# A two-layer decoder: the first attention in 24 units with tiled products, and the quantised mixing on whole numbers

### What does this kernel compute?

```python
# attention of layer 0: B, T = 2, 256; H, Hkv, dh = 32, 8, 16; G = 4
Q = apply_rope((X @ Wq).reshape(Bs, Ts, H, dh))
K = apply_rope((X @ Wk).reshape(Bs, Ts, Hkv, dh))
V = (X @ Wv).reshape(Bs, Ts, Hkv, dh)
scores = jnp.einsum('bkgtd,bksd->bkgts', Qh, Kh) / jnp.sqrt(jnp.float32(dh))
scores = jnp.where(causal[None, None, None], scores, -jnp.inf)
attn = jax.nn.softmax(scores, axis=-1)
out = jnp.einsum('bkgts,bksd->bkgtd', attn, Vh)
...
return out @ Wo
# mixing of layer 0: x1 the normalised stream, x2 the context, scales and zero points given
def fake_quant(x, scale, zp):
    q = jnp.clip(jnp.round(x / s + z), QMIN, QMAX)     # 0 to 255
    return (q - z) * s
return jnp.matmul(fake_quant(x1, ...), fake_quant(x2, ...))
```

### Which lines change?

- The attention goes in 24 units, three to a pair of key/value heads: one with the first 128 queries of both (8 heads by 128 keys), and one for each with the second 128 queries (4 heads by 256 keys). Each unit uses two score banks, and units alternate between two pairs of banks.
- A score product takes 64 rows of the array (partitions 0 to 63 or 64 to 127); the keys are packed once, with the same content in both halves, and need two of six transposes a tile where they needed four of eight.
- A value product takes 32 columns of the array, with the values padded to 32 columns instead of 128; the two heads of a pair lie in different column groups.
- The weights aren't divided. The reciprocals of the sums are taken once a batch, spread by GpSimd and TensorE, and VectorE multiplies the output by them.
- Weights out of PSUM: VectorE copies five banks of a pair, ScalarE one (before, four and two for the same heads).
- GpSimd makes Vz before the split of Wo, and quantises the context instead of VectorE, in three steps instead of four, to whole numbers from -128 to 127 held exactly; the low part of the context isn't made, and the mixing takes two products for each block instead of three.
- The stream is quantised in three steps instead of four; the zero point of the stream goes in with the copy out of PSUM, that of the context as a term on the row sums that ScalarE adds to the stream, and the scales with the addition of the product.

The diff, cut to its core; of the removed lines only a few are shown, the removed functions are those of the kernel before:

```diff
+HEADS0 = (0, 2, 4, 6, 1, 3, 5, 7)
+ACT_TURNS = (0, 2, 4, 5)
+DVE_TURNS = (1, 3)
...
         Wqkvl = at("Wqkvl", [P, KC, QKV0], F32R, r.end - size([P, KC, QKV0], F32))
...
+        r = region(STAGE0_END)
+        P0 = r("P0", [P, 3, 8, P])
+        RBC = r("RBC", [P, 2, D])
+        OTf = r("OTf", [P, 2, D])
...
-            v.tensor_tensor(turned(stage, t, 1), PS[t].rearrange("p (k n) -> p k n", k=KC),
-                            turned(stage, t, 0).bitcast(F32), ALU.subtract).then_inc(xt_lo, 1)
+            if stage == LNQ:
+                v.scalar_tensor_tensor(out=turned(stage, t, 1),
+                                       in0=PS[t].rearrange("p (k n) -> p k n", k=KC),
+                                       scalar=mix[:, 0:1], in1=turned(stage, t, 0).bitcast(F32),
+                                       op0=ALU.add, op1=ALU.subtract).then_inc(xt_lo, 1)
...
+            pool.wait_ge(pj_raw, 2 * NT)
+            pool.memset(Vz[:, :, :, :], 0.0).then_inc(vz, 1)
+            pool.wait_ge(vz, 1)
+            for t in range(NT):
+                v0 = (H0 + KV0) * DH0
+                values = QKV[:, t, v0:QKV0].rearrange("p (k two d) -> p k two d", two=2, d=DH0)
+                slots = Vz[:, t, :, :].rearrange("p (k two) (s d) -> p k two s d", two=2, d=DH0)
+                for i in range(2):
+                    pool.tensor_scalar(slots[:, :, i, i, :], values[:, :, i, :], 1.0, 1.0, ALU.mult,
+                                       ALU.mult).then_inc(vz, 1)
             pool.wait_ge(ld_wo0, 16)
             pool.wait_ge(cb, 5)
...
+            pool.wait_ge(ld_ctx, 16)
+            pool.wait_ge(cb, 7)
+            for i in range(3):
+                for b in range(2):
+                    raw, out = [x[:, b, :, :].rearrange("p k n -> p (k n)") for x in (C2raw, C2h)]
+                    if i == 0:
+                        pool.tensor_scalar(raw, raw, rquant[:, 2:3], quant[:, 3:4], ALU.mult, ALU.add)\
+                            .then_inc(c2_q, 1)
+                    elif i == 1:
+                        pool.wait_ge(c2_q, b + 1)
+                        pool.tensor_scalar(raw, raw, MAGIC, MAGIC, ALU.add, ALU.max).then_inc(c2_q, 1)
+                    else:
+                        pool.wait_ge(c2_q, b + 3)
+                        pool.tensor_scalar(out, raw, MAGIC + 255.0, -(MAGIC + 128.0), ALU.min, ALU.add)\
+                            .then_inc(c2_q, 1)
+            for b in range(2):
+                pool.wait_ge(l0_rec, b + 1)
+                if b:
+                    pool.wait_ge(rb_done, 2)
...
+                for i in ACT_TURNS:
+                    n = 6 * t + i
+                    act.wait_ge(kq_tr, n + 1)
+                    dst = QT[:, 4 * i:4 * i + 4, :] if i < 4 else KT[:, 4 * i - 16:4 * i - 12, :]
+                    act.activation(dst[:, :, t * P:(t + 1) * P],
+                                   PS[n % 4].rearrange("p (k n) -> p k n", n=P),
                                    ACT.Copy).then_inc(kq_act, 1)
...
+            def exps0(u):
+                b, m, kind = u // 12, u // 3, u % 3
+                if u >= 3:
+                    act.wait_ge(t0_done, 2 * (u - 2))
+                heads, w = (4, P) if kind == 0 else (2, 2 * P)
+                for e in range(2):
+                    act.wait_ge(m0_done, 2 * u + e + 1)
+                    for i in range(heads):
+                        kv = HEADS0[(2 * m + (i // 2 if kind == 0 else kind - 1)) % 8]
+                        r = 2 * e + i % 2
+                        first = 4 * e + i * (w // P)
+                        ins = act.activation(
+                            P0[:, u % 3, first:first + w // P, :].rearrange("p k n -> p (k n)"),
+                            PS[2 * (u % 2) + e][:, i * w:(i + 1) * w], ACT.Exp,
+                            bias=nmax0[:, u % 4, 4 * e + i:4 * e + i + 1],
+                            accum_out=Lsum[:, b, int(kind > 0), r, kv:kv + 1])
+                    ins.then_inc(e0_done, 1)
...
+            def turned0_act(u):
+                act.wait_ge(t0_done, 2 * u + 1)
+                if u >= 6:
+                    act.wait_ge(pv0_done, 3 * (u // 3 - 1))
+                act.activation(PT0[:, (u // 3) % 2, u % 3, 0, :, :],
+                               PS[4].rearrange("p (k n) -> p k n", n=P), ACT.Copy).then_inc(t0_act, 1)
...
+            def spread_act(b):
+                for i in range(2):
+                    act.wait_ge(rb_done, 2 * b + i + 1)
+                    if b:
+                        act.wait_ge(o0_mul, 2)
+                    act.activation(RBC[:, i, :], PS[(4, 0)[b] + i], ACT.Copy).then_inc(rb_act, 1)
...
+            for u in range(24):
+                if u == 15:
+                    spread_act(0)
+                exps0(u)
+                if u == 17:
                     outputs_hi(0)
+                if u >= 2 and (u - 2) % 3 == 0:
+                    turned0_act(u - 2)
...
+            def offset(t):
+                act.wait_ge(xn_done, 4 * LNQ + t + 1)
+                act.activation(INTER[:, t, 0:D], XN[:, t, :], ACT.Copy, accum_out=xsum[:, t:t + 1])\
+                    .then_inc(x_off, 1)
+                act.wait_ge(x_off, 3 * t + 1)
+                act.activation(shift[:, t:t + 1], xsum[:, t:t + 1], ACT.Identity, bias=mix[:, 4:5],
+                               scale=mix[:, 3:4]).then_inc(x_off, 1)
+                act.wait_ge(x_off, 3 * t + 2)
+                act.activation(X[:, t, :], X[:, t, :], ACT.Identity, bias=shift[:, t:t + 1])\
+                    .then_inc(x_off, 1)
...
+                for i in range(6):
+                    n = 6 * t + i
                     if n >= 4:
-                        pe.wait_ge(kq_dve if i % 2 else kq_act, (n - 4) // 2 + 1)
+                        before = (n - 4) % 6
+                        turns, done = (ACT_TURNS, kq_act) if before in ACT_TURNS else (DVE_TURNS, kq_dve)
+                        pe.wait_ge(done, len(turns) * ((n - 4) // 6) + turns.index(before) + 1)
...
+            pe.wait_ge(kq_act, 4 * len(ACT_TURNS))
+            pe.wait_ge(kq_dve, 4 * len(DVE_TURNS))
+            def scores0(u):
+                b, m, kind = u // 12, u // 3, u % 3
                 c = b * 256
+                out = PS[2 * (u % 2):2 * (u % 2) + 2]
+                if u >= 2:
+                    pe.wait_ge(e0_done, 2 * (u - 1))
+                for i in range(4 if kind == 0 else 2):
+                    kv = HEADS0[(2 * m + (i // 2 if kind == 0 else kind - 1)) % 8]
+                    q = slice(c, c + P) if kind == 0 else slice(c + P, c + 2 * P)
+                    k = slice(c, c + P) if kind == 0 else slice(c, c + 2 * P)
+                    w = k.stop - k.start
+                    for e in range(2):
+                        rows = slice(64 * e, 64 * e + 64)
+                        pe.matmul(out[e][:, i * w:(i + 1) * w], QT[rows, 2 * kv + i % 2, q],
+                                  KT[rows, kv, k], start=(i == 0), stop=False, skip_group_check=True)
+                for e in range(2):
+                    if kind == 0:
+                        ins = pe.matmul(out[e], identb[:, :], maskb[:, :, :], start=False, stop=True,
                                         skip_group_check=True)
                     else:
+                        ins = pe.matmul(out[e].rearrange("p (h n) -> p h n", h=2)[:, :, P:2 * P],
                                         identb[:, :], maskb[:, 0:2, :], start=False, stop=True,
                                         skip_group_check=True)
                     ins.then_inc(s0_done, 1)
...
+            def turn0(u):
+                for e in range(2):
+                    pe.wait_ge(e0_done, 2 * u + e + 1)
+                    if u >= 1:
+                        if e == 0 and (u - 1) % 3 == 0:
+                            pe.wait_ge(t0_act, (u - 1) // 3 + 1)
                         else:
+                            pe.wait_ge(t0_dve, dve_turns(u - 1) - (1 - e))
+                    if u == 13:
+                        pe.wait_ge(rb_act, e + 1)
                     for i in range(4):
+                        ins = pe.transpose(PS[4 + e][:, i * P:(i + 1) * P], P0[:, u % 3, 4 * e + i, :],
                                            ident[:, :])
                     ins.then_inc(t0_done, 1)
...
+            def pv0(m, part):
+                b = m // 4
+                if part == 0:
+                    pe.wait_ge(t0_act, m + 1)
+                    pe.wait_ge(t0_dve, dve_turns(3 * m))
+                    if m == 0:
+                        pe.wait_ge(vz, 1 + 2 * NT)
+                else:
+                    pe.wait_ge(t0_dve, dve_turns(3 * m + 2))
+                if m == 4 and part < 2:
+                    pe.wait_ge(o0_mul, part + 1)
+                out, tile = PS[6 + int(part > 0)], 2 * b + int(part == 2)
+                for j in range(2):
+                    kv = HEADS0[(2 * m + j) % 8]
+                    col = slice(32 * (kv // 2), 32 * (kv // 2) + 32)
+                    if part == 0:
```

(206 more changed lines are left out.)

187 lines of the change are left out of this document (49 added, 138 removed).

### What did one profiled run look like?

How to read it: one execution, slowest core, us unless ns; L and a number is a source line. 1 busy time by engine, 2 the same in 40 slices (tenths; PEclk the granted TensorE clock), 3 DMA queues, 4 the chain that set the end, 5 groups by cost and what they waited for, 6 DMA issues and landing times.

```text
span 1558.9 us, 25809 instructions
## 1 busy us (share of the span) xinstructions
PE 1445.1 (93%) x7664; PEld 1229.3 (79%) x7672; DVE 953.9 (61%) x1872; ACT 591.8 (38%) x1293; POOL 825.3 (53%) x998
## 2 busy tenths in 40 slices
PE   5799798899999999999978999999999999999948
PEld 5555587678888888888867888889898989888835
DVE  7775877466656666566554565655656474746544
ACT  3576265243434334343322443333334342424311
POOL 4479244375666556655353664646465554636330
PEclk9899999999999999999999999999999999999978
DMA  4100055187778778776760665564746464746640
GB/s 154 48 1 1 14 209 149 54 256 250 246 237 260 219 247 252 227 255 218 258 209 34 201 200 183 160 206 144 226 141 222 148 225 145 229 134 209 195 130 28
DMA packets 200465, 269.87 MB, mean 173 GB/s; under 512 B 12595, under 2 KB 144051, under 8 KB 199891
## 3 DMA queue, kind: packets, MB, share of 16 engines
q1 hardware_dynamic: 200402, 269.12, 54.1%
HBM read 167.36 MB, written 101.71 MB: 173 GB/s over the span
## 4 chain that ended last, share of the span: by engine, by line
PE 78%; DVE 9%; issue 5%; DMA 3%; POOL 3%; ACT 2%; SPq 0%; ACTq 0%; POOLq 0%; DVEq 0%; another core or an unknown queue 0%
PE bank L843 19%; PE bank L727 16%; PE bank L728 16%; PE bank L729 16%; PE bank L1776 3%; PE bank L1803 2%; POOL P L1417 2%; PE bank L817 2%; DVE negm L1026 1%; DMA moved<-PR 1%; PE bank L1730 1%; DMA PD<-moved 1%; PE bank L1712 1%; PE bank L1665 1%; PE bank L1727 1%
## 5 line engine op out<-in xcount | busy, mean ns | idle before, releaser
L1157 POOL TENSOR_SCALAR PR<-PR,lrec 128x768 f32<-128x768 f32 x256 | 232.1, 907 | 447.0 <-DVE lrec L1039 444.2
L843 PE MATMUL bank<-PT,V 128*128 128x256 f32 x1536 | 360.2, 385 | 26.9 <-issue 25.0
L843 PEld LDWEIGHTS bank<-PT,V 128*128 128x128 f32 x1536 | 287.9, 193 | 65.5 <-issue 29.4
L1047 DVE STREAM_TRANSPOSE PT<-PD 128x768 f32<-128x768 f32 x256 | 248.4, 971 | 48.5 <-DMA PD<-moved 46.6
L933 ACT ACTIVATE PR<-bank,nmx,qsc 128x768 f32<-128x768 f32 x128 | 126.9, 992 | 291.0 <-DVE nmx L1031 285.0
L937 ACT ACTIVATE PR<-bank,negm 128x768 f32<-128x768 f32 x128 | 115.4, 902 | 252.8 <-DVE negm L1034 252.8
L727 PE MATMUL bank<-KTh,qTh 128*128 128x512 f32 (+1 forms) x512 | 187.9, 367 | 12.8 <-ACT PR L937 5.0
L728 PE MATMUL bank<-KTl,qTh 128*128 128x512 f32 (+1 forms) x512 | 173.4, 339 | 0.0
L729 PE MATMUL bank<-KTh,qTl 128*128 128x512 f32 (+1 forms) x512 | 172.8, 337 | 0.0
L1034 DVE TENSOR_REDUCE negm<-bank 128x1 f32<-128x768 f32 x128 | 121.3, 948 | 29.9 <-PE bank L729 27.7
L1026 DVE TENSOR_REDUCE negm<-bank 128x1 f32<-128x768 f32 x128 | 121.0, 945 | 15.8 <-PE bank L729 14.5
(11 more groups left out here) (250 smaller groups left out, 3080.5 us busy)
## 6 DMA issues: line engine op xcount, KB each, us to landing
moved<-PR SPq DMA_DIRECT2D x256, 384.0 KB, 2.9
PD<-moved SPq DMA_DIRECT2D x256, 384.0 KB, 3.7
WQraw<-in_wq SPq DMA_DIRECT2D x64, 256.0 KB, 4.0
WOraw<-in_wo SPq DMA_DIRECT2D x64, 256.0 KB, 4.2
WKVraw<-in_wkv SPq DMA_DIRECT2D x16, 512.0 KB, 4.3
GUraw<-in_gu SPq DMA_DIRECT2D x8, 896.0 KB, 5.0
WDraw<-in_wd SPq DMA_DIRECT2D x7, 512.0 KB, 3.3
C2raw<-in_ctx SPq DMA_DIRECT2D x1, 2048.0 KB, 11.1
```

Of the source, the lines that this page charges most:

```text
L843: ins = pe.matmul(m[:, 0:2 * P], V[:, base + k, :], PT[:, i % 2, k, :], start=(k == 0), stop=(k == KT6 - 1))
L1047: v.transpose(dst.rearrange("p k (c j) -> p c k j", c=4), PD[:, t % 4, :].rearrange("p (c k i) -> p c k i", c=4, i=32))\
L1157: pool.tensor_scalar(PR[:, t % 4, :], PR[:, t % 4, :], lrec[:, t % 4:t % 4 + 1], 1.0, ALU.mult, ALU.mult).then_inc(s.pn, 1)
```

### How fast was the old version?

| | before |
|---|---|
| time, median of 3 runs | 1560.28 us (1556.84 to 1560.45) |
| time of the profiled execution | 1560.71 us |
| its span | 1558.9 us |
| busy, PE / DVE / ACT / POOL | 1445.1 / 953.9 / 591.8 / 825.3 us |
| share of PE in the chain that ended last | 78% |
| share of L1417 (GpSimd, weights by sums) in that chain | 2% |
| share of L1730 (values) and L1712 (transposes of weights) in it | 1% and 1% |

### Did it help?

The kernel now needs 1.7% less time.

The changed kernel takes 1534.18 us, median of 4 runs (1532.78 to 1535.21), against 1560.37 us of the kernel before beside it (4 runs, 1556.84 to 1561.61): a ratio of 0.9828, 95% interval 0.9811 to 0.9845. So 26 to 31 us are gone.

The account below looks back on a forecast made before the run. Attention was bound by GpSimd's scaling in the first half and TensorE in the second, afterwards by three engines near 7.5 us a pair. Savings of 20 (attention), 9 (preparation) and 2 (mixing) sum to 31 us: 1529 us, range 1510 to 1549.

Parts of the forecast that it names:

- the products would overlap and TensorE's values would halve: Attention: a pair's two value products run side by side in different column groups; TensorE's values 5.2 to 2.6 us.
- The scaling by the sums: Attention, first half: GpSimd's scaling is on the path, 4.20 us in a period of 5.8; the change removes it.
- 20 us in the attention: Attention: 79 instead of 99 us, from eight pairs at about 9.3 us (74) plus 5 to fill and spread.
- Filling and spreading: Attention: 5 us to fill and to spread the sums, beside 74 us for eight pairs.
- the tail: End of the attention: claimed to hide behind the first output tiles; no size given.
- the scores would gain little: Attention, TensorE: little gain expected in the scores; scores and transposes took 2.5 us a group before.
- 9 us in the preparation: Queries and keys: fewer transposes and copies, about 1.2 us a tile, and a faster product beside Wo's split: 9 saved.
- the split of Wo leaving VectorE's rotation alone: Preparation: the 5.10 us product overlapping GpSimd's split of Wo should fall to a later tile's 0.75.
- the fewer transposes: Preparation: two of eight transposes a tile and one VectorE copy go, about 1.2 us a tile.
- 2 us in the mixing: Mixing: four steps of about 0.55 us saved on VectorE, 2 us net of ScalarE's new terms.
- The rest stays: Whole kernel: the change acts between about 20 and 201 us of the 1558.9 us span; the rest is unchanged.
- The way to the other side: Attention: serial column-tiled products with own weight loads, over 12.5 us a pair, quantising slows VectorE: near 1568 us; slower 0.03.

Follow-up runs that it names:

- the two other comparisons: The unedited changed kernel against the kernel before, run beside the experiments: 1534.08 against 1563.82 us (ratio 0.9804), and 1530.68 against 1562.00 us (0.9808).
- the two repeats: The changed kernel once more, with nothing edited, twice: 1534.08 us, and on another chip 1530.68 us.

### Why was the prediction right, and where its terms were off?

The forecast was 1529 us (1510 to 1549), 31 us less than before; 1534.18 was measured, 26 less, and 30 and 31 less in the two other comparisons. Direction and range held, and so did the mechanism in the attention. Some terms were off both ways and cancelled.

**Main cause.** TensorE set the pace of the attention, and the two value products of a pair of heads now run side by side in different groups of 32 columns. The four matmul records of two products take 0.98 us there; with the heads' order alone put back, so that both share a column group, they take 1.83 us, the stage from the attention's first maximum to the second tile's addition of the output product grows from 86.0 to 101.7 us, and the kernel takes 1547.03 us instead of 1534.08. Without the overlap only 1.8 of the stage's 17.5 us remain (103.5 before). Of the 29.7 us between the two kernels run beside this one (1563.82 and 1534.08), 13.0 thus hang on the overlap; 8.6 hang on when GpSimd splits the output weights Wo into a high and a low part, told below. The forecast said that the products would overlap and TensorE's values would halve, from 5.2 to 2.6 us a pair of heads: they take 2.9, three times 0.98. The Trainium skill, in "TensorE: Matmul & The Clock Gate", Part 3 on packing small matmuls, tells of several column tiles running at once, with 2.38 times the speed for three of 32 columns; the traces here agree with it, with 1.83 to 0.98 us, a factor of 1.87, for two.

**The scaling by the sums.** It was said to be on the path only in the first half, close before TensorE. That held: with it alone taken out of the kernel before, 6.0 us were gained (1557.81 against 1563.82), and a group took TensorE's 5.16 us in the first half too, where it had taken 5.83.

**20 us in the attention.** 17.5 were measured (103.5 to 86.0 us). Up to the output product alone the forecast was 99 to 79 us; 97.9 and 80.3 were measured (from the first maximum at 59.41 to 157.3, and at 49.96 to 130.26). The steady pair was put at 9.3 us with three engines nearly even; it takes 8.7, with TensorE busy 97 to 98% of it, VectorE and ScalarE at most 84%. Filling and spreading was the term that was mis-sized: 80.3 us less eight pairs of 8.7 leaves 10.7 where 5 were given. The pair in which the first batch's sums are spread takes 12.4 us, and the tail, said to hide behind the first output tiles, stands on the chain right up to them: 2.05 us of the second spread and 2.70 of the last values (125.51 to 130.26). That the 79 us were met within 1.3 is luck in part: eight pairs took 4.8 us less than forecast, filling and spreading 5.7 more. That the scores would gain little held: a pair of heads takes about 2.65 us of scores and masks (0.43 and 0.33 twice, 0.59 and 0.54 once) against 2.4 for two groups before, though they use 64 rows each. The Trainium skill, in "TensorEngine Tiling (Array Packing)", Theoretical Speedup, gives up to 2 times for a dimension of 64 or less; no gain of that size shows here, where two 64-row products with 256 keys take 0.22 us together and two full ones of that width took 0.23; exchanging the order of the two halves made no difference either (1532.66 against 1530.68 us).

**9 us in the preparation.** The sum held (9.4), its parts didn't. 4.3 were given to the split of Wo leaving VectorE's rotation alone, 4.8 to the fewer transposes. With the split alone put back ahead, the first maximum came 6.95 us later: 4.4 for the product that took 5.12 us instead of 0.75, and the rest because TensorE, waiting for it, fell to 1.2 GHz for 6.8 us. The remaining 2.5 are what the subtraction leaves. As 0.3 of them stand ahead of the first transposes (the slow product ended at 25.76 before and at 25.42 with the split put back), at most 2.2 belong to the fewer transposes and copies: that term was given at twice its size, and the split's place, worth 6.95 where 4.3 were given, at too little. The GPSIMD Engine Reference of the Trainium skill, in its specifications, names contention with VectorE's instructions that have two inputs in SBUF; the trace agrees: before, GpSimd's two-input subtraction ran from 20.08 to 25.06 us, and VectorE's product, begun at 20.66, took 5.10 us instead of 0.75.

```profile
20.08 4.98 POOL L1393 TENSOR_TENSOR Wol<-Wo0raw,Woh 128x2048 fp32r<-128x2048 f32 x1
```

The product ended 0.70 us after the subtraction; with the split put back it ended 0.69 us after it (25.42 and 24.73). That is about its whole normal time, so it looks held until the subtraction was over rather than slowed.

**2 us in the mixing.** 2.5 were measured (38.6 to 36.1 us from the second tile's addition to the first feed-forward transposes on the chain). ScalarE's new terms stayed beside VectorE's chain but for one place: 0.61 us of a sum over a row stand on it at 151.44, and not in the two repeats.

**"The rest stays."** In the profile after, the untouched rest took 3.9 us more (1361.0 to 1364.9). It isn't the change's: the same changed kernel showed 1357.0 us in another execution, and the kernel before without its scaling 1365.5. In the profiles where this part took over 1364 us, TensorE stood 7 to 11 us longer at 1.2 GHz than in those under 1362. The kernel before alone ran from 1556.84 to 1564.94 us over the three comparisons. By stage the forecast of 31 stands against 29.4.

**The way to the other side** was that the column-tiled products run one after the other, with over 12.5 us a pair and 1568 us. Made to do that, they gave 10.8 us a pair and 1547 us, still faster than before: the price of the serial products was exaggerated. No separate weight load showed between them, as they started 0.43 us apart, a quarter of the 1.72 us of the four full-width ones. GpSimd's quantising of the context didn't slow VectorE: its copies took 682 ns on average, against 686 before.

### What carries over to other kernels?

Sum TensorE's time for one period from the chain before asking what an engine in front of it costs: here taking the visible scaling away gained 7.1 us in the attention, and letting the value products overlap 15.7. Where the stationary operand is narrow, give products that follow each other different column groups; the order of the heads alone was worth 13 us. And moving a GpSimd operation out of VectorE's way can be worth more than the delay it causes, where TensorE waits for VectorE and its clock falls meanwhile: here 4.4 us of delay cost 7.

### What did the hardware show that wasn't expected?

GpSimd's one-input operations over 128x2048 took 2.05 us with multiply and add, but 7.10 and 7.09 us with add and maximum, and with minimum and add (groups by line of the profile after):

```profile
L1448 POOL TENSOR_SCALAR C2raw<-C2raw 128x2048 f32<-128x2048 f32 x2 | 14.2, 7102 | 0.0
L1451 POOL TENSOR_SCALAR C2h<-C2raw 128x2048 fp32r<-128x2048 f32 x2 | 14.2, 7092 | 0.0
...
L1444 POOL TENSOR_SCALAR C2raw<-C2raw,rquant,quant 128x2048 f32<-128x2048 f32 x2 | 4.1, 2052 | 0.0
```

On VectorE the steps of the kernel before took 1.40 us over as many elements. It costs nothing here, since the context is ready at 82.5 us and is needed after 136; constants alone don't make the difference, as the split's multiply by two constants over 128x2048 took 1.90 us (line L1432); whether the maximum and minimum do wasn't tried.

One kernel without any edit differs by 8.5 us (1357.0 to 1365.5) between executions, on two chips, in the part from the feed-forward on, so a profile's span alone decides nothing below half a per cent.
